# Product-keys layer: tiles one by one, sums alternating with dense products, one-hots contiguous per token

### What does this kernel compute?

```python
x_norm = x * rsqrt(mean(x * x) + 1e-5) * norm_w
q = (x_norm @ wq).reshape(B, T, HEADS, 2, DIM_KEY)      # 8 heads, 128 values
sim = einsum('bthpd,hkpd->pbthk', q, keys)              # 64 keys a side
s1, i1 = top_k(sim[0], 16)
s2, i2 = top_k(sim[1], 16)
all_scores = s1[..., :, None] + s2[..., None, :]
final_scores, pk = top_k(all_scores, 16)
final_idx = take_along_axis(i1 * 64 + i2, pk)           # of 4096 experts
hidden = gelu(einsum('btd,bthkd->bthk', x_norm, expert_down[final_idx]))
hidden = hidden * relu(final_scores)
out = x + einsum('bthk,bthkd->btd', hidden, expert_up[final_idx])
```

### What was edited?

- Tiles go one by one. After the sums of each step k come four chunks of the outputs of the tile before and four chunks of the hidden values of the next tile. A hidden matmul streams 128 tokens instead of 256, so there are twice as many.
- The selection, written as pieces of one or a few instructions, is dealt out to VectorE in portions per step (`NEXT_QUOTA`, `LATER_QUOTA`), in place of whole selections during the dense products.
- The one-hots of the low place lie as (token, place) instead of (place, token), so that the stationary operand of each sum is contiguous, where it was strided by 16 elements (32 bytes). For this ScalarE copies each low place 128 times along a row (`place`, 128x2048 bf16, one buffer), and VectorE compares the copy with a row of 0..127.

```diff
@@ -194,12 +194,14 @@
     m.up = carve(NC, D)
     m.wkey = carve(KD, 2 * PH * PKEYS)
     m.xnT = carve(KD, TOK)
-    m.iotax = carve(P * SUB // 2).bitcast(BF16).rearrange("p (a t) -> p a t", t=SUB)
+    m.placed = carve(P * SUB // 2).bitcast(BF16).rearrange("p (t a) -> p t a", t=SUB)
+    m.iota_hi = m.iotag[:, :, :].rearrange("p j e -> p (j e)")[:, 0:NC * SUB // 2].bitcast(BF16).rearrange("p (a t) -> p a t", t=SUB)
+    m.iota_lo = m.iotap[:, 0:P // 2].bitcast(BF16)
     attf = m.att[:, :, :].rearrange("p n d -> p (n d)")
     m.lo, m.hi, m.hw = [], [], []
     for n in range(2):
         o = n * 2048
-        m.lo.append(attf[:, o:o + 1024].bitcast(BF16).rearrange("p (a t) -> p a t", t=SUB))
+        m.lo.append(attf[:, o:o + 1024].bitcast(BF16).rearrange("p (t a) -> p t a", t=SUB))
         m.hi.append(attf[:, o + 1024:o + 1280].bitcast(BF16).rearrange("p (a t) -> p a t", t=SUB))
         m.hw.append(attf[:, o + 1280:o + 2048].bitcast(BF16).rearrange("p (m a t) -> p m a t", m=3, t=SUB))
     m.sims, m.rest = [m.ht[0][:, :], m.tokens4[:, :]], m.ht[1][:, :]
@@ -1252,12 +1254,14 @@
 B_SIM, B_HID, B_G, B_OUT, B_TR = 0, 1, 3, 5, 7
-NQ, NS = NC // 2, P // SUB
-TURN_FIRST = [4] + [13] * (GROUPS - 1)
-SIMILAR_AT = (12, 13, 14, 15)
-TURN_SECOND = 2
+NQ, NS = 8, P // SUB
+CQ = NC // NQ
+SIMILAR_AT = (2, 3)
+TURN_AT = 5
+NEXT_QUOTA = (24, 24, 6, 6, 200)
+LATER_QUOTA = (0, 0, 0, 0, 0, 24, 24, 24)
 WEIGHTS_AT = (3, 5, 7, 8, 9, 10, 11, 12)
@@ -1347,7 +1351,7 @@
         if i % 4 == 0 and i:
             group(i // 4 - 1)
         if i > 4:
-            advance(selection, 32)
+            advance(selection, 10)
     group(NT // 4 - 1)
@@ -1365,7 +1369,8 @@
 def iotax_pool(e, m, s):
     e.wait_ge(s["y1_done"], GT)
-    e.iota(m.iotax, [[1, P], [0, SUB]], base=0, channel_multiplier=0, allow_small_or_imprecise_dtypes=True).then_inc(s["iotax_ready"], 1)
+    e.iota(m.iota_hi, [[1, NC], [0, SUB]], base=0, channel_multiplier=0, allow_small_or_imprecise_dtypes=True)
+    e.iota(m.iota_lo, [[1, P]], base=0, channel_multiplier=0, allow_small_or_imprecise_dtypes=True).then_inc(s["iotax_ready"], 1)
@@ -1538,32 +1543,35 @@
 def keyed_pe(e, m, s):
     banks = m.banks
-    def outputs(g, n, q):
+    def outputs(i, q):
         if q == 0:
-            e.wait_ge(s["ld_up"], 16 * SPLIT)
-            e.wait_ge(s["weighed_hid"], NS * (2 * g + n + 1))
-            if g > 0:
-                e.wait_ge(s["out_added"], 2 * (g - 1) + n + 1)
-        for c in (2 * q, 2 * q + 1):
-            x = e.matmul(banks[:, B_OUT + n, 0:D], m.hid[:, c, n * P:(n + 1) * P], m.up[:, c, :],
+            e.wait_ge(s["weighed_hid"], NS * (i + 1))
+            if i == 0:
+                e.wait_ge(s["ld_up"], 16 * SPLIT)
+            if i > 1:
+                e.wait_ge(s["out_added"], i - 1)
+        for c in range(CQ * q, CQ * (q + 1)):
+            x = e.matmul(banks[:, B_OUT + i % 2, 0:D], m.hid[:, c, i % 2 * P:(i % 2 + 1) * P], m.up[:, c, :],
                          start=(c == 0), stop=(c == NC - 1))
-        x.then_inc(s[f"out{n}_done"], 1)
-    def hidden(g, q):
-        k, b = NQ * g + q, B_HID + q % 2
+        x.then_inc(s[f"out{i % 2}_done"], 1)
+    def hidden(i, q):
+        k = NQ * i + q
+        b = B_HID + k % 2
         if k == 0:
...
             e.wait_ge(s["gelu_done"], k - 1)
-        for h in range(2):
+        for h in range(CQ):
             for c in range(KD):
-                x = e.matmul(banks[:, b, h * G2:(h + 1) * G2], m.downT[:, c, (2 * q + h) * P:(2 * q + h + 1) * P],
-                             m.xnT[:, c, g * G2:(g + 1) * G2], start=(c == 0), stop=(c == KD - 1))
+                x = e.matmul(banks[:, b, h * P:(h + 1) * P], m.downT[:, c, (CQ * q + h) * P:(CQ * q + h + 1) * P],
+                             m.xnT[:, c, i * P:(i + 1) * P], start=(c == 0), stop=(c == KD - 1))
         x.then_inc(s["hid_done"], 1)
     def turn_over(i):
@@ -1581,83 +1589,94 @@
             e.wait_ge(s["weighed_hid"], step - 1)
         for t in range(SUB):
             for part in range(3):
-                x = e.matmul(banks[:, B_G + n, t * NC:(t + 1) * NC], m.lo[n][:, :, t], m.hw[n][:, part, :, t],
+                x = e.matmul(banks[:, B_G + n, t * NC:(t + 1) * NC], m.lo[n][:, t, :], m.hw[n][:, part, :, t],
                              start=(part == 0), stop=(part == 2))
         x.then_inc(s["g_done"], 1)
-    for g in range(GROUPS):
-        i0, i1 = 2 * g, 2 * g + 1
-        hidden(g, 0)
-        hidden(g, 1)
-        for q in range(NQ):
-            if g > 0:
-                for n in range(2):
-                    outputs(g - 1, n, q)
-            if 0 < q < NQ - 1:
-                hidden(g, q + 1)
-            if q == TURN_FIRST[g]:
-                turn_over(i0)
-            if q in SIMILAR_AT and g + 1 < GROUPS:
-                half = SIMILAR_AT.index(q)
-                similar_pe(e, m, s, i0 + 2 + half // 2, half % 2)
-        for step in range(2 * NS):
-            spread(i0 + step // NS, step % NS)
-            if step == TURN_SECOND:
-                turn_over(i1)
-    for n in range(2):
-        for q in range(NQ):
-            outputs(GROUPS - 1, n, q)
+    for q in range(NQ):
+        hidden(0, q)
+    turn_over(0)
+    for i in range(NT):
+        for k in range(NS):
+            spread(i, k)
+            if i > 0:
+                outputs(i - 1, k)
+            if i + 1 < NT:
+                hidden(i + 1, k)
+                if k == TURN_AT:
+                    turn_over(i + 1)
+            if i + 2 < NT and k in SIMILAR_AT:
+                similar_pe(e, m, s, i + 2, SIMILAR_AT.index(k))
+    for q in range(NQ):
+        outputs(NT - 1, q)
 def keyed_act(e, m, s):
     banks = m.banks
-    def gelu(g, q):
-        k = NQ * g + q
+    def gelu(i, q):
+        k, slot = NQ * i + q, slice(i % 2 * P, (i % 2 + 1) * P)
         e.wait_ge(s["hid_done"], k + 1)
-        if g > 0:
-            for n in range(2):
-                e.wait_ge(s[f"out{n}_done"], NQ * (g - 1) + q + 1)
-        elif q == 0:
+        if i > 1:
+            e.wait_ge(s[f"out{i % 2}_done"], NQ * (i // 2 - 1) + q + 1)
+        elif k == 0:
             e.wait_ge(s["mixed"], 2 * NT)
-        e.activation(m.hid[:, 2 * q:2 * q + 2, :].rearrange("p c t -> p (c t)"), banks[:, B_HID + q % 2, :], ACT.Gelu
-                     ).then_inc(s["gelu_done"], 1)
+        e.activation(m.hid[:, CQ * q:CQ * (q + 1), slot], banks[:, B_HID + k % 2, :].rearrange("p (c t) -> p c t", c=CQ),
+                     ACT.Gelu).then_inc(s["gelu_done"], 1)
+    def place(i, k):
+        step = NS * i + k
+        e.wait_ge(s["turn_copied"], i + 1)
+        if step > 0:
+            e.wait_ge(s["lo_made"], step)
+        e.copy(m.placed, bcast(m.turn[i % 2][:, 1, k * SUB:(k + 1) * SUB], "p (t o) -> p t o", [P, SUB, P], o=1)
+               ).then_inc(s["lo_places"], 1)
     def turn_over(i):
         e.wait_ge(s["packs_turned"], i + 1)
         if i > 1:
-            e.wait_ge(s["weighed_hid"], NS * (i // 2 * 2))
+            e.wait_ge(s["weighed_hid"], NS * (i - 1))
         e.copy(m.wpart[i % 2][:, 0, :], banks[:, B_TR, 0:P])
         e.copy(m.turn[i % 2].rearrange("p a n -> p (a n)"), banks[:, B_TR, P:3 * P]).then_inc(s["turn_copied"], 1)
-    for g in range(GROUPS):
-        i0 = 2 * g
-        for q in range(NQ):
-            gelu(g, q)
-            if q == TURN_FIRST[g]:
-                turn_over(i0)
-            if q in SIMILAR_AT and g + 1 < GROUPS:
-                half = SIMILAR_AT.index(q)
-                similar_act(e, m, s, i0 + 2 + half // 2, half % 2)
-        turn_over(i0 + 1)
-def keyed_dve(e, m, s, own, selection):
+    for q in range(NQ):
+        gelu(0, q)
+    turn_over(0)
+    place(0, 0)
+    place(0, 1)
+    for i in range(NT):
+        for k in range(NS):
+            if k + 2 < NS:
+                place(i, k + 2)
+            elif i + 1 < NT:
+                place(i + 1, k + 2 - NS)
+            if i + 1 < NT:
+                gelu(i + 1, k)
+                if k == TURN_AT:
+                    turn_over(i + 1)
+            if i + 2 < NT and k in SIMILAR_AT:
+                similar_act(e, m, s, i + 2, SIMILAR_AT.index(k))
+def keyed_dve(e, m, s, own, selections):
     banks = m.banks
     def spread(i, k):
         n, step = k % 2, NS * i + k
         cols = slice(k * SUB, (k + 1) * SUB)
-        one = lambda a, w: bcast(a, "p (o t) -> p o t", [P, w, SUB], o=1)
         e.wait_ge(s["kept"], i + 1)
...
             e.wait_ge(s["g_done"], step - 1)
-        e.tensor_tensor(m.hi[n], m.iotax[:, 0:NC, :], one(m.turn[i % 2][:, 0, cols], NC), ALU.is_equal).then_inc(*own.up())
-        e.tensor_tensor(m.lo[n], m.iotax, one(m.turn[i % 2][:, 1, cols], P), ALU.is_equal)
+        e.tensor_tensor(m.hi[n], m.iota_hi, bcast(m.turn[i % 2][:, 0, cols], "p (o t) -> p o t", [P, NC, SUB], o=1),
+                        ALU.is_equal).then_inc(*own.up())
+        e.wait_ge(s["lo_places"], step + 1)
```

(65 more changed lines are left out.)

### Where does the old version spend its time?

The page is one execution under the profiler, slowest core; times in us unless marked ns, Lnnn a source line. Parts: engine busy times, 40 slices in busy tenths (PEclk is TensorE's granted clock), DMA queues, the critical chain, the costliest instruction groups (busy, mean ns, idle before and its releaser), DMA issues.

```text
span 1968.9 us, 38953 instructions
## 1 busy us (share of the span) xinstructions
PE 1752.3 (89%) x14224; PEld 1540.9 (78%) x14224; DVE 1280.8 (65%) x5267; ACT 413.1 (21%) x1434; POOL 142.7 (7%) x166
## 2 busy tenths in 40 slices
PE   7877689999954999997279999999999999999989
PEld 3444489999854999987159989798897988979888
DVE  5994511111134333222788999999999999999993
ACT  4884133333230111111230110201101011010100
POOL 0000011111061111101310000000000000000000
PEclk9996589999956999999676886958769597795957
DMA  6000445555364777773420000000000000000000
GB/s 211 12 1 11 155 161 177 197 185 186 123 215 152 258 253 249 252 272 105 134 99 2 2 6 2 1 7 1 7 2 1 7 1 7 2 1 7 1 7 6
DMA packets 90994, 171.18 MB, mean 87 GB/s; under 512 B 7989, under 2 KB 43701, under 8 KB 90422
## 3 DMA queue, kind: packets, MB, share of 16 engines
q1 hardware_dynamic: 83990, 150.07, 22.5%
q0 software_dynamic: 6816, 18.62, 3.1%
HBM read 152.15 MB, written 16.52 MB: 86 GB/s over the span
## 4 chain that ended last, share of the span: by engine, by line
PE 77%; DVE 9%; DMA 2%; issue 2%; POOL 2%; ACT 1%; DVEq 0%; POOLq 0%
PE banks L1584 21%; PE banks L1565 11%; PE banks L1138 11%; PE banks L1551 10%; PE banks L886 7%; PE banks L870 7%; PE banks L1163 3%; PE banks L636 2%; PE banks L1382 1%; DVE ybias L1472 1%; POOL hs L980 1%; DVE ybias L1466 1%; DVE weights L1462 1%; DMA hs<-rows_out,slots 1%; POOL weights L980 1%
## 5 line engine op out<-in xcount | busy, mean ns | idle before, releaser
L1584 PE MATMUL banks<-att 128*128 128x32 bf16 x6144 | 420.8, 250 | 26.2 <-DVE att L1662 26.0
L1584 PEld LDWEIGHTS banks<-att 128*128 128x128 bf16 x6144 | 414.4, 156 | 37.8 <-DVE att L1662 33.1
L1565 PE MATMUL banks<-weights 128*128 128x256 f32 x1024 | 255.3, 398 | 0.8 <-ACT weights L1303 0.8
L1551 PE MATMUL banks<-weights 128*128 128x256 f32 x1024 | 240.6, 382 | 0.0
L1565 PEld LDWEIGHTS banks<-weights 128*128 128x128 f32 x1024 | 205.4, 202 | 32.5 <-issue 2.1
L1551 PEld LDWEIGHTS banks<-weights 128*128 128x128 f32 x1024 | 196.0, 192 | 34.7 <-issue 8.6
L1624 ACT ACTIVATE weights<-banks 128x512 f32<-128x512 f32 x128 | 76.5, 597 | 616.6 <-PE banks L1551 600.9
L1660 DVE TENSOR_TENSOR att<-weights,xg 128x2048 bf16<-128x2048 bf16 x128 | 155.9, 1218 | 0.0
L886 PEld LDWEIGHTS banks<-tokens,weights 128*128 128x128 f32 x1248 | 147.0, 194 | 3.7 <-DVE tokens L905 1.0
L886 PE MATMUL banks<-tokens,weights 128*128 128x128 f32 x1248 | 147.5, 277 | 1.1 <-DVE tokens L905 0.6
L1138 PEld LDWEIGHTS banks<-ht,weights 128*128 128x128 f32 x1248 | 145.4, 192 | 1.9
(11 more groups left out here) (241 smaller groups left out, 2208.0 us busy)
## 6 DMA issues: line engine op xcount, KB each, us to landing
weights<-in_w1T SPq DMA_DIRECT2D x39, 1024.0 KB, 5.1
weights<-in_W SPq DMA_DIRECT2D x39, 1024.0 KB, 6.2
weights<-in_W SPq DMA_DIRECT2D x47, 512.0 KB, 3.8
rows_out<-ys SPq DMA_DIRECT2D x78, 128.0 KB, 1.7
weights<-in_w2T SPq DMA_DIRECT2D x8, 1024.0 KB, 11.5
weights<-in_downT SPq DMA_DIRECT2D x4, 1024.0 KB, 5.3
weights<-in_up SPq DMA_DIRECT2D x4, 1024.0 KB, 7.5
weights<-in_xT SPq DMA_DIRECT2D x4, 512.0 KB, 4.3
```

The costliest lines, as they stand in the source:

```text
L1551: x = e.matmul(banks[:, B_OUT + n, 0:D], m.hid[:, c, n * P:(n + 1) * P], m.up[:, c, :], start=(c == 0), stop=(c == NC - 1))
L1565: x = e.matmul(banks[:, b, h * G2:(h + 1) * G2], m.downT[:, c, (2 * q + h) * P:(2 * q + h + 1) * P], m.xnT[:, c, g * G2:(g + 1) * G2], sta ...
L1584: x = e.matmul(banks[:, B_G + n, t * NC:(t + 1) * NC], m.lo[n][:, :, t], m.hw[n][:, part, :, t], start=(part == 0), stop=(part == 2))
```

### How fast was the old version?

| | before |
|---|---|
| time, median of 3 runs | 1974.21 us (1973.74 to 1975.14) |
| time of the profiled execution | 1970.16 us |
| its span | 1968.9 us |
| mean granted TensorE clock | 0.821 |
| TensorE matmuls busy | 1752.3 us (89%) |
| VectorE busy | 1280.8 us (65%) |
| ScalarE busy | 413.1 us (21%) |
| chain that ended last | PE 77%, DVE 9% |

### Faster or slower?

The kernel now needs 1.6% less time.

| | before | after |
|---|---|---|
| time, median | 1973.97 us (4 runs beside the changed kernel) | 1941.78 us (1940.18 to 1944.32) |
| ratio | | 0.9837, 95% interval 0.9824 to 0.9850 |
| span of the profiled execution | 1968.9 us | 1938.9 us |
| mean granted TensorE clock | 0.821 | 0.908 |

The changed kernel is 1.6% faster, 32 us. The page of the changed kernel: busy time per engine, then slices of VectorE (DVE), ScalarE (ACT) and of the granted clock.

The account below looks back on a forecast made before the run. VectorE, at 6.9 us a step against TensorE's 6.1, was to be the only bound of the stage. Savings of 20 us of idle time and 16 us in the tail, together 36 of 1974 us, gave 1938 us, range 1912 to 1968.

Parts of the forecast that it names:

- the steady part: Product-keys stage ahead of 1900 us: about 49 us of VectorE idle time, of which alternating dense work with sums returns 20.
- the tail: Last outputs at the end of the stage: one tile's 16 us instead of two tiles' 32, saving 16 us.
- VectorE becomes the only bound: Product-keys stage: VectorE keeps 6.9 us a step while TensorE falls to 6.1, so VectorE alone sets the time.
- the term for TensorE: TensorE's work in a step of the stage: 2.2 us of sums and 3.9 us of dense work, 6.1 us.
- The sums were put at 45 ns a matmul: Sum matmuls on TensorE: from 68 ns to about 45 with a contiguous stationary operand, 2.2 us for a step's 48.
- The dense work was taken as unchanged: Outputs and hidden products on TensorE: 31 us a tile from their busy times before, 3.9 us a step.
- a clock that drops behind each short run of sums: Slower case: dense work at mean clock 0.75 takes 5.2 us a step, sums keep 3.3, near 2090 us; slower has chance 0.12.
- ScalarE's copies: 128 copies of 2048 elements on mostly idle ScalarE, made two steps ahead: about 2 us each, 250 us in all.

### Why was the prediction right in the time and wrong in a bound?

**What caused the gain.** The kernel got 32 us faster because VectorE's waits in the middle tiles are gone, and a tile now comes every 57.8 us instead of 60.1. The twelve tiles from tile 2 to tile 14, before and after:

```profile
1165.67:1887.10 721.43, 698.29 (x6264) 629.54 (x6262) 686.95 (x3144) 75.54 (x140) 0.00 (x0) 0.76 0.01 4
...
1138.18:1831.55 693.37, 692.27 (x7014) 637.93 (x7012) 688.77 (x3146) 256.25 (x239) 0.00 (x0) 0.96 0.01 4
```

VectorE works 687 and 689 us in them, and idles 34.5 us before and 4.6 after. Most of what it waited for before were sums and turned results from TensorE (us in total, times, longest, from 1165 to 1887 us):

```profile
DVE weights L1670 <- PE banks L1584: 22.2, 18, 2.1
DVE hs L1457 <- PE banks L1574: 9.7, 5, 2.7
```

Both parts of the change are needed for it. Alternating sums and dense products with the old strided one-hots took 1987.14 us against 1975.97 before, 0.6% slower, at 60.6 us a tile. The new layout in the old order took 1982.79 us, 0.4% slower. Together they took 1941.78 us against 1973.97. The new order gives VectorE and TensorE work for each other at every step, so a tile costs the larger of their sums. VectorE's is 57.8 us; TensorE's is 60.6 us with strided one-hots and about 58 with contiguous ones. A third thing is needed beside them, the early start of the stage: with 32 instead of 10 pieces of selection put back into the norms ahead of it, the changed kernel took 1965.87 us, and only 10 of the 32 us were left.

**The time and its sum.** Forecast were 1938 us and 36 us saved, 20 in the steady part and 16 in the tail; measured 1941.78 us and 32 saved. The tail from the last weighing to the end went from 32.1 to 19.5 us, 12.6 where 16 were forecast: its matmuls fell from 29.68 to 16.70 us and not from 32 to 16. VectorE's idle time ahead of the tail fell by 32 us in the middle and by 4 in the filling, and grew by 17 in the last tile's sums. That makes 20, as forecast, but out of parts that the forecast did not name, so the closeness of this term is luck.

**"VectorE becomes the only bound" failed.** The prediction gave TensorE 6.1 us a step, 49 us a tile, and VectorE 6.9 a step. With 64 us of VectorE's work taken out of the changed kernel the time was 1939.28 us, the same, and TensorE needed 58.0 us a tile without a gap, as good as VectorE's 57.8 in the change. VectorE's 57.8 are 7.2 us a step and not 6.9, since the forecast's mean counts steps of the last tile too, where there is no selection. The missed step is the term for TensorE. By the starts of its matmuls from tile 2 to tile 14, a tile of the changed kernel holds 22.7 us of sums, 31.3 of dense products and 3.8 of others. Three things were wrong in the term:

- The sums were put at 45 ns a matmul, 17.6 us a tile, from routing sums at 39 ns whose stationary operand is contiguous. Measured are 60 ns (48 in 1413.20 to 1416.07 us), where the strided layout has 67 (1413.47 to 1416.68 us in the run with the order alone). The routing sums had both operands contiguous, which the prediction overlooked. Their 39 ns, moreover, are busy time over matmuls, with the ends of four blocks in it; inside a block of the kernel before they begin every 33 ns, at a clock of 0.50:

```profile
243.79 1.25 PE L819 MATMUL banks<-ht,hs 128*128 128x39 bf16 x32 [7.95 <-DVE ht L803]
```

  With the moving operand read as one run as well, the sum matmuls took 25 ns. The Trainium skill's page "SBUF — State Buffer", section "Door 1: The DMA port swizzle", says that accesses crossing from one 16-byte line to the next pay a penalty; the strides here are 32 bytes, and the trace agrees with 60 against 25 ns.
- The similarity products of a later tile and the turning of a result, which TensorE also does in each tile, were left out. They take 3.8 us a tile, in two blocks of the first kind and one of the second:

```profile
1382.00 1.88 PE L1387 MATMUL banks<-weights 128*128 128x512 f32 x4
...
1406.43 0.49 PE L1582 MATMUL banks<-ident,hs 128*128 128x128 f32 x3
```

- The dense work was taken as unchanged, at 31 us a tile. It measured 31.3, but by two errors that cancel. The 31 us are busy time, which counts the overlap of one block with the next; at full clock a block of outputs and one of hidden values advance in 1.80 and 1.79 us, 28.7 us a tile. The clock took back 2.6: outputs of a step come right behind 2.9 us of sums, and 23 of the 119 complete blocks took over 2.5 us. TensorE in the changed kernel:

```profile
1370.29 3.62 PE L1558 MATMUL banks<-weights 128*128 128x256 f32 x8
...
1378.41 1.96 PE L1558 MATMUL banks<-weights 128*128 128x256 f32 x8
```

  and the granted clock in a stretch with such outputs, and behind it:

```profile
1402.00:1404.00 2.00, 2.00 (x6) 1.55 (x6) 2.00 (x4) 0.31 (x1) 0.00 (x0) 0.50 0.00 0
...
1406.00:1408.00 2.00, 2.00 (x30) 1.99 (x29) 2.00 (x3) 1.34 (x4) 0.00 (x0) 1.00 0.00 0
```

  The same eight matmuls take 1.96 us at 2.4 GHz and 3.62 at 1.2 GHz. Over the layer the outputs' busy time rose from 240.6 to 285.4 us. The forecast named a clock that drops behind each short run of sums as the way to end slower, at 2090 us with a mean of 0.75; the clock from 1018 to 1876 us was 0.95, so the loss stayed at 45 us of busy time. With each run of sums cut in two the outputs fell to 258.7 us, and the time stayed at 1943.02 us, since VectorE's pace stood.

The error of 9 us a tile cost no time, as TensorE's 58 us happen to end where VectorE's 57.8 do. With 3 us more, as in the run with strided sums, the whole gain was gone.

The Trainium skill's page "TensorE: Matmul & The Clock Gate", section "What's actually happening", says that the low level is the default and activity releases it. In the kernel before, TensorE shows 10.00 busy us in 10.00 us of strided sums at a granted clock of 0.50, so a full busy time in the profile did not go with the high level there.

**What it did not see.** In the last tile there is no selection, so VectorE needs some 3.3 us for a step and TensorE 4.66: VectorE's idle time there grew from 4.6 to 21.3 us. With sums of 25 ns these steps took 21.1 us instead of 35.5. Then the start: fewer pieces of selection in the norms ahead of the stage let TensorE begin at 990.8 us instead of 1003.5. With 32 pieces put back in place of 10 the kernel took 1965.87 us, some 23 us more; one wait of VectorE for the turned result grew from 2.0 to 21.2 us. So the small number is needed once the tiles go one by one.

**ScalarE's copies** were right: 1.9 us each against 2 forecast, 243 us in all, and 1.0 us of waiting on VectorE. The Trainium skill's page "ScalarE: Activation LUTs", section "What ACT_TABLE_LOAD costs", states 186 ns and 0.833 ns an element for an ACTIVATE with immediate scale and bias. An estimate from it for 2048 elements is 1892 ns, and the trace agrees with 1897 for the copy. In the old order the same copies cost VectorE 31.1 us of waits; there ScalarE's program puts them behind the Gelus and the turned result, which is the likely reason and was not tested alone.

**What stays open.** What TensorE would take with only the moving operand contiguous wasn't tried, nor were less work on VectorE and faster sums together, so how far the middle can fall below 57.8 us isn't known. Nor was the kernel before run with 10 pieces of selection in its norms, so what the small number does in the old order isn't shown.

### What carries over to other kernels?

When two engines are each full in turn, interleaving helps only if both of their sums fit under the old period, so add up each engine's work for one period, with the clock it will be granted after the reordering, and compare both with the old one. Two changes that each lose can gain together: test the pair, and then each of them alone to know why. The small matmuls here became fast only with both operands contiguous, so look at the strides of both before borrowing a rate from another row. Count every kind of work that an engine does in a period, the small kinds too, and take rates from starts and not from busy time, in which pipelined instructions overlap.

### What did the runs show of the hardware that was not expected?

- A bf16 matmul of 128x128 by 32 columns, loads included, advances every 67 ns with both operands strided by 32 bytes, 60 with only the stationary one contiguous, and 25 with both, at a granted clock of 1.00.
- At a clock of 0.50 the sums with both operands strided advance no slower: in the kernel before 150 of them in 10.00 us are 67 ns, and at 1.00 they take 67 ns too. Blocks of eight dense f32 matmuls go from 1.96 us to 3.62.
- TensorE shows busy 100% in all windows of the changed kernel from 1300 to 1800 us, and yet with both operands of the sums contiguous it was busy 690.6 of 858 us from 1018 us on; a full digit there did not show how fast its operands came.
